# Moving VectorE's two row normalisations behind the second reciprocal in an attention and feed-forward kernel

**Profiler page.** One profiled execution on the slowest core, in us unless ns is written; L12 is line 12 of the kernel. 1 busy time (PEld: TensorE's weight loads), 2 busy tenths in 40 slices (PEclk: granted clock), 3 DMA queues, 4 the chain that ended last, 5 costly groups with the idle time before them and its releaser, 6 DMA issues.

```text
span 246.4 us, 6550 instructions
## 1 busy us (share of the span) xinstructions
PE 237.9 (97%) x2518; PEld 177.3 (72%) x2518; DVE 189.3 (77%) x480; ACT 193.0 (78%) x481; POOL 182.2 (74%) x222
## 2 busy tenths in 40 slices
PE   7989999999999999999999999999999999999982
PEld 3365777777777787778777877777877777878872
DVE  1598788888888879778888679787788679876545
ACT  3689988989998669998799668999699668996520
POOL 1858899999969677988589675955588774955952
PEclk9999999999999999999999999999999999999999
DMA  6980100040000010000001000000000000000000
GB/s 167 261 211 3 24 3 0 3 97 3 0 3 3 12 25 0 3 0 3 3 0 40 16 3 3 3 0 3 3 0 4 21 3 1 4 0 3 3 21 21
DMA packets 6142, 5.98 MB, mean 24 GB/s; under 512 B 640, under 2 KB 4736, under 8 KB 6112
## 3 DMA queue, kind: packets, MB, share of 16 engines
q1 hardware_dynamic: 5440, 4.26, 6.8%
q0 software_dynamic: 560, 1.11, 2.1%
q10 hardware_dynamic: 112, 0.20, 0.3%
HBM read 3.93 MB, written 0.52 MB: 18 GB/s over the span
## 4 chain that ended last, share of the span: by engine, by line
PE 87%; DVE 5%; POOL 2%; DMA 2%; issue 2%; ACT 1%; POOLq 0%; DVEq 0%
PE pv_bank L878 24%; PE score_bank L848 17%; PE ptr_lo L865 12%; PE score_bank L886 5%; PE score_bank L782 4%; PE proj_bank L831 2%; PE pv_bank L824 2%; PE proj_bank L820 2%; PE proj_bank L819 2%; PE pv_bank L825 2%; PE ptr_hi L865 2%; DMA x_sb<-in_x 2%; PE score_bank L783 2%; PE score_bank L784 2%; DVE negmax L619 1%
## 5 line engine op out<-in xcount | busy, mean ns | idle before, releaser
L312 POOL TENSOR_TENSOR probs<-probs,rden 128x512 f32<-128x512 f32 x125 | 127.7, 1041 | 44.5 <-DVE rden L624 40.8
L467 ACT ACTIVATE probs<-score_bank,negmax 128x512 f32<-128x512 f32 x128 | 88.0, 688 | 9.7 <-DVE negmax L619 5.0
L619 DVE TENSOR_REDUCE negmax<-score_bank 128x1 f32<-128x512 f32 x128 | 84.5, 682 | 6.1 <-PE score_bank L848 5.9
L878 PE MATMUL pv_bank<-probsT,values 128*64 128x256 f32 x496 | 60.3, 385 | 0.0
L473 ACT ACTIVATE probsT<-ptr_lo 128x512 f32<-128x512 f32 x63 | 37.4, 593 | 22.8 <-PE ptr_lo L865 22.2
L634 DVE COPY probsT<-ptr_hi 128x512 f32<-128x512 f32 x63 | 43.0, 682 | 13.9 <-PE ptr_hi L865 13.7
L865 PEld LDWEIGHTS ptr_lo<-ident,probs 64*128 64x128 f32 x504 | 38.2, 139 | 16.5 <-issue 12.4
L878 PEld LDWEIGHTS pv_bank<-probsT,values 128*64 128x64 f32 x496 | 32.8, 136 | 15.5
L865 PE MATMUL ptr_lo<-ident,probs 64*128 64x64 f32 x504 | 42.7, 225 | 1.2 <-ACT values L463 0.7
L865 PE MATMUL ptr_hi<-ident,probs 64*128 64x64 f32 x504 | 43.0, 225 | 0.0
L865 PEld LDWEIGHTS ptr_hi<-ident,probs 64*128 64x128 f32 x504 | 38.2, 139 | 0.8
(11 more groups left out here) (194 smaller groups left out, 388.3 us busy)
## 6 DMA issues: line engine op xcount, KB each, us to landing
ctx_sb<-in_ctxT SPq DMA_DIRECT2D x1, 576.0 KB, 9.2
wq_sb<-in_Wq SPq DMA_DIRECT2D x2, 256.0 KB, 5.6
wo_sb<-in_Wo SPq DMA_DIRECT2D x1, 512.0 KB, 9.2
w_sb<-in_w SPq DMA_DIRECT2D x2, 256.0 KB, 8.0
wk_sb<-in_Wk SPq DMA_DIRECT2D x2, 192.0 KB, 5.3
wv_sb<-in_Wv SPq DMA_DIRECT2D x2, 192.0 KB, 5.7
x_sb<-in_x SPq DMA_DIRECT2D x1, 384.0 KB, 7.6
ctx_hi<-ctx_hi POOLq DMA_DIRECT2D x3, 128.0 KB, 2.4
```

What stands on the lines that cost most here:

```text
L312: nc.gpsimd.tensor_tensor(probs[:, u % 2, i, :], probs[:, u % 2, i, :], rden[:, u % 2, i:i + 1].to_broadcast([P, NK]), ALU.mult).then_inc( ...
L467: nc.scalar.activation(probs[:, u % 2, i, :], score_bank[i][:, :], ACT.Exp, bias=negmax[:, u % 2, i:i + 1], accum_out=den[:, u % 2, i:i + ...
L619: nc.vector.tensor_reduce(negmax[:, u % 2, i:i + 1], score_bank[i][:, :], AX_X, ALU.max, negate=True).then_inc(maxed, 1)
L878: ins = nc.tensor.matmul(pv_bank[cols(h, DH), 0:NQ], values[:, kt, c:c + DH], probsT[:, u % 2, h, kt, :], start=(kt == 0), stop=(kt == KT ...
```

**Starting point.**

| | before |
|---|---|
| median of 3 runs | 248.29 us (247.74 to 248.43) |
| the profiled execution's own time | 248.17 us |
| its span | 246.4 us |
| granted TensorE clock | 0.999 |
| TensorE busy | 237.9 us, 97% of the span |
| VectorE busy | 189.3 us, 77% |
| ScalarE busy | 193.0 us, 78% |
| GpSimd busy | 182.2 us, 74% |

**Computes.**

```python
# per batch; B=4, Nq=256, Nk=512, HEADS=16, DIM_HEAD=64
xn   = layernorm(x)
q, k, v = xn @ Wq, ctx @ Wk, ctx @ Wv
attn = softmax(q k^T * 64**-0.5)            # per head, 256 x 512
x2   = x + (attn v) @ Wo + bo
t    = layernorm(x2)                        # "norm2" in the kernel
y    = t + relu(t @ w1 + b1) @ w2 + b2
out  = x2 + layernorm(y) * gamma + beta
```

**Modification.** In the three fourth slots the two `norm2` calls of VectorE stand behind the reciprocal of the next unit's second tile, instead of ahead of the subtraction that keeps the low half of k. They then stand directly ahead of the late copy of the transposed probabilities. No instruction is added or removed, and no wait's value is changed.

```diff
                 if u + 2 == UNITS:
                     keep_y(LAST - 1)
-                if fb >= 0 and p == TT_SLOT:
-                    norm2(fb, 0)
-                    norm2(fb, 1)
                 if u == 0:
                     row_rden(1, 0)
                 if u + 2 < UNITS:
...
                 if more and u != 1:
                     row_rden(u + 1, 1)
+                if fb >= 0 and p == TT_SLOT:
+                    norm2(fb, 0)
+                    norm2(fb, 1)
                 keep_transposed(u, 1, ptr_hi if more else score_bank[3])
                 if u == 1:
                     row_rden(u + 1, 1)
```

**Predicted.** The prediction took TensorE to bound the kernel (87% of the chain that ended last). A gain of 0.1 us from an earlier GpSimd and a loss of 0.1 us summed to no change: 248.3 us, between 247.7 and 248.9.

**Outcome.** Change in run time: +0.88%.

The kernel became slower: 250.4 us (median of 6 runs, 250.21 to 250.87) against 248.2 us before. The ratio is 1.0088, with a 95% interval of 1.0078 to 1.0098, so 2.2 us over three slots, 0.73 us for each.

What follows compares the result with a forecast made beforehand.

Steps and rivals of the forecast that it cites:

- The normalisations then run at about 94.3 to 94.9: VectorE, behind the second reciprocal in the three fourth slots: the moved pair was to run from about 94.3 to 94.9.
- The rows are ready near 94.9 ... so nothing waits there.: TensorE's transposes of the normalised rows: they load at 95.20, rows ready near 94.9, so no wait was expected.
- All behind them ... comes about 0.25 us later.: VectorE behind the moved pair: late copy, fourth maximum and third reciprocal were to come about 0.25 us later than before.
- GpSimd's fourth multiplication: End of GpSimd's four multiplications: about 0.1 us later than 98.22, about where TensorE starts the second half's transposes.
- The k subtraction and the first reciprocal: VectorE, without the normalisations ahead: these two and the third maximum were to come 0.51 us earlier.
- the second reciprocal: VectorE: it can't come earlier by the full 0.51 us, since the second exponential's sum is read until 94.21.
- An earlier GpSimd: Multiplications starting near 93.6 instead of 94.09 were to free only 0.03 us of TensorE per slot, 0.1 us for three.
- the later third reciprocal: GpSimd's third tile's multiplication waits for it: 0 to 0.1 us lost per slot.
- The rival of the forecast: Later fourth maximum delays fourth exponential and last reciprocals: 0.25 us per slot, 249.0 us; slower by over 0.3%: chance 0.10.

**Why the prediction was wrong.**

The forecast was no change, 248.3 us between 247.7 and 248.9; the kernel took 250.4, slower by 2.2 us.

**The main cause.** In its new place the pair of row normalisations on VectorE runs beside GpSimd's multiplications of the next unit's tiles, and each is held to the end of the multiplication that is running. The pair takes 1.38 us from start to end instead of 0.59, in each of three slots. With the same instructions in the same place, but reading PSUM instead of SBUF, the pair took 0.71 us and the kernel 248.72. With the old order and GpSimd made busy beside the pair, it took 1.38 us and the kernel 250.56.

The Trainium skill states such a rule ("SBUF — State Buffer", section "SBUF: two separate sides"): VectorE and GpSimd share one pair of SBUF ports, and a VectorE instruction that needs both of its ports and a GpSimd instruction lock each other out for a whole instruction. By the Trainium skill's "VectorE: DVE Perf Modes" (section "Mode 2×_2P — use both read ports for one tensor") an fp32 operation on one tensor with a scalar, from SBUF to SBUF, is of that kind, and one with PSUM as its source is not. The traces agree as far as VectorE goes: from SBUF the instruction took up to 1.08 us beside GpSimd, from PSUM at most 0.41. They show no hold of GpSimd by VectorE (its pair took 2.04 us either way). That it is this lock, and no other link between the engines, is the pages' word.

**The step that failed.** "The normalisations then run at about 94.3 to 94.9": their length was taken from rows in which GpSimd was idle. Two sentences earlier the same forecast had GpSimd multiply from 93.6 on. The overlap stood in its own numbers, and its price was not asked for. The pair ran from 94.00 to 95.38 in a trace in which TensorE was 0.31 us ahead of the one before: it started as forecast (94.31 by the forecast's clock) and took 1.38 us where the forecast had 0.6.

**"The rows are ready near 94.9 ... so nothing waits there."** This fell with the step above. The rows came at 95.38, where TensorE wanted them at 95.13 for matmuls that then started at 95.53, and from the q projection to the next transposes it took 2.15 us instead of 1.75.

**"All behind them ... comes about 0.25 us later."** It was 1.03 us. The late copy of the transposed probabilities stood 0.09 us behind the q projection's load (94.59 against 94.50) before the change, and 1.12 us (95.31 against 94.19) after it. It is enough for the whole loss by itself: with the rows early and VectorE delayed by 1 us of other work in that place, the kernel took 250.44 us. TensorE then waited for the low half of the transposed rows ahead of the scores, which the forecast did not look at, and for GpSimd's fourth multiplication. That one, forecast 0.1 us later, ended 0.86 us later in the changed kernel (4.58 us behind the q projection's load, 94.19 to 98.77, against 3.72).

**What held.** The k subtraction and the first reciprocal moved forward as forecast, and the second reciprocal stayed bound to the second exponential's sum (read until 93.89, reciprocal at 93.92). An earlier GpSimd was worth next to nothing, as forecast: in the run with the PSUM source the transposes came 1.71 us behind the q projection, against 1.75, so 0.04 us. That run lacks the hold, and its 248.72 us lies in the forecast's range; the 0.5 us between it and the kernel before is the plain price of the place (with instructions of 0.40 us instead of 0.34), of which the forecast had 0.1 us per slot for the later third reciprocal and the trace shows about 0.16 (from the first transposes to the next q projection 4.88 us, where it was 4.72).

**The rival of the forecast** had the right direction and named the later fourth maximum and last reciprocals, at 0.25 us per slot. The loss per slot was 0.73 to 0.78 us. Of it the later fourth multiplication, which this rival's path leads to, took 0.20 us (from the first score matmul to the first one with the values 2.20 us, where it was 2.00); the late rows' 0.40 us and the wait for their low half were not in it.

**What to carry to other kernels.**

Before a VectorE instruction of the form that was held here (fp32 `tensor_scalar` from SBUF to SBUF) is moved, look at what GpSimd does in the stretch that it moves to: a duration read beside an idle GpSimd need not hold beside a busy one, and each such instruction can wait for the end of a GpSimd instruction, here up to 1.08 us for 0.34 us of work. Other forms have to be looked at each for itself: a maximum over SBUF columns was not held. Of two held instructions back to back each waited anew; with one of them left in the idle stretch, the kernel took 248.37 us, as before. This wait had no releaser in the profile: it showed as a longer busy time, so compare the shortest and the longest duration of one line.

**What the runs showed of the hardware.**

- A held instruction ended 0.07 to 0.10 us after the GpSimd instruction that it waited for, with 128 columns to do, in each run where one was held. Beside an idle GpSimd it lasts 0.34 us from start to end, so by these times most of that was over when the wait ended.
- The hold was seen one way only: GpSimd's pair of multiplications took 2.04 us with normalisations held beside it and without, and the profile shows no gap between the two.
- A maximum over SBUF columns (two instructions, 864 columns, 1.09 us) and the same normalisation from PSUM (0.39 to 0.41 us) ran beside a GpSimd multiplication without being held.
- Behind the hold three waits of TensorE stood in a row (the late rows 0.40 us, the low half of the transposed rows 0.18, the fourth multiplication 0.20), so VectorE's 1.0 us of delay was paid at 0.78 us in the slot. With the rows early and the same delay from other work it was paid at 0.76 us, most of it ahead of the scores.
